# Graph attention: masked scores and one-hots made earlier, node scores and running maxima kept in arrays

**Profile.** The page is one execution under the profiler, slowest core; times in us unless marked ns, Lnnn a source line. Parts: engine busy times, 40 slices in busy tenths (PEclk is TensorE's granted clock), DMA queues, the critical chain, the costliest instruction groups (busy, mean ns, idle before and its releaser), DMA issues. The chain is left out here.

```text
span 8324.4 us, 106106 instructions
## 1 busy us (share of the span) xinstructions
PE 5633.5 (68%) x23206; PEld 3899.8 (47%) x23206; DVE 5815.8 (70%) x15674; ACT 3358.2 (40%) x10637; POOL 6033.9 (72%) x6415
## 2 busy tenths in 40 slices
PE   7779656676666667677667676666655555888885
PEld 4445323343444444444444444444444444676664
DVE  8998678888666666666666665555544444888887
ACT  3334367777455543433233341000001111666665
POOL 5777767776777767777677776777777776766664
PEclk9999988888888889989899997888855656778887
DMA  2112144443222234444444445444433322211111
GB/s 85 59 60 71 58 138 120 120 120 100 75 63 63 63 89 131 119 119 119 139 118 119 119 119 136 117 116 116 116 78 62 62 61 56 52 49 49 49 48 38
DMA packets 631764, 747.82 MB, mean 90 GB/s; under 512 B 256917, under 2 KB 490025, under 8 KB 631001
## 3 DMA queue, kind: packets, MB, share of 16 engines
q0 software_dynamic: 239264, 571.34, 24.1%
q1 hardware_dynamic: 391592, 169.55, 8.1%
q10 hardware_dynamic: 272, 0.14, 0.0%
HBM read 615.74 MB, written 124.77 MB: 89 GB/s over the span
## 5 line engine op out<-in xcount | busy, mean ns | idle before, releaser
L958 DVE TENSOR_TENSOR acc<-acc,ps 128x256 f32 (+3 forms) x4704 | 1762.9, 375 | 1539.2 <-PE ps L2002 1230.7
L1284 POOL DMA_INDIRECT rows<-table_gcn,index_dst x1976 | 1882.2, 953 | 672.1 <-issue 568.2
L2002 PE MATMUL ps<-rows,hot 128*128 128x256 f32 (+2 forms) x5536 | 1514.5, 409 | 1230.9 <-DMA rows<-table_gcn,index_dst 469.9
L2002 PEld LDWEIGHTS ps<-rows,hot 128*128 128x128 f32 x5536 | 1104.6, 246 | 1629.8 <-issue 713.5
L1895 ACT ACTIVATE ut<-u,fld 128x128 f16<-128x128 f16 x1568 | 541.8, 392 | 1533.3 <-DVE u L1943 1530.3
L1284 POOL DMA_INDIRECT rows<-table_gat,index_dst x830 | 783.1, 944 | 378.6 <-issue 241.6
L1284 POOL DMA_INDIRECT rows<-table_mean,index_src x782 | 739.4, 945 | 249.5 <-issue 234.1
L1284 POOL DMA_INDIRECT rows<-table_lin,index_dst x782 | 738.0, 944 | 246.9 <-issue 235.6
L1248 PE MATMUL ps<-prod,hot 128*128 128x257 f32 x1568 | 587.3, 489 | 369.0 <-DVE acc L958 198.5
L1986 PE MATMUL ps<-prod,ut 128*128 128x392 f16 x3136 | 750.3, 368 | 0.3 <-ACT ut L1895 0.3
L1284 POOL DMA_INDIRECT hot_v<-table_gcn,index_dst x576 | 547.9, 951 | 175.4 <-issue 164.5
(11 more groups left out here) (447 smaller groups left out, 11241.1 us busy)
## 6 DMA issues: line engine op xcount, KB each, us to landing
fld<-dst_rows SPq DMA_DIRECT2D x98, 544.0 KB
rows<-table_gcn,index_dst POOLq DMA_INDIRECT x1976
table_gcn<-acc SPq DMA_DIRECT2D x147, 128.0 KB
fld<-left_rows SPq DMA_DIRECT2D x147, 128.0 KB
pay<-dst_rows SPq DMA_DIRECT2D x832, 1.0 KB
rows<-table_gat,index_dst POOLq DMA_INDIRECT x830
rows<-table_lin,index_dst POOLq DMA_INDIRECT x782
rows<-table_mean,index_src POOLq DMA_INDIRECT x782
```

The costliest lines, as they stand in the source:

```text
L958: c.nc.vector.tensor_tensor(to, to, product, ALU.add).then_inc(c.added.sem, 1)
L1284: pool.indirect_dma_start(to(q, j), None, table, bass.IndirectOffsetOnAxis(ap=c.idx[k][:, t:t + 1], axis=0)).then_inc(c.gathered[q % per]. ...
L2002: pe.matmul(c.ps[:, bank(q, j), 0:used], c.hot[:, r % 2, j, :], row_of(c, s, r, j, used), start=True, stop=True).then_inc(c.mm.sem, 1)
```

**Starting point.**

| what | value |
|---|---|
| time, median of 3 runs | 8326.5 us (8325.91 to 8328.99) |
| span of the profiled execution | 8324.4 us |
| busy share: PE, DVE, ACT, POOL | 68%, 70%, 40%, 72% |
| attention: DVE additions L2509, x1664 | 393.0 us, 278 ns each |
| attention: POOL gathers L1284, x830 | 783.1 us, 944 ns each |
| attention: four flips of a block (PE L2572) | 0.63 us in the row that starts at 7507.86 |

**Task.**

```python
a_src = jnp.einsum('nhc,hc->nh', xs, att_src)
a_dst = jnp.einsum('nhc,hc->nh', xd, att_dst)
e = jax.nn.leaky_relu(a_src[src] + a_dst[dst], NEG_SLOPE)
m = jax.ops.segment_max(e, dst, num_segments=N)
ee = jnp.exp(e - m[dst])
denom = jax.ops.segment_sum(ee, dst, num_segments=N)
alpha = ee / (denom[dst] + 1e-16)
msg = xs[src] * alpha[:, :, None]
out = jax.ops.segment_sum(msg, dst, num_segments=N)
```

**Patch.** On ScalarE the group that is masked is q + 2 and no longer q + 1; two of its four blocks stand ahead of the exponential of group q, two behind it, with the copy of the transposed one-hots of q + 1 between. The waits of `masked` on the flips keep their form. On VectorE the one-hots of q + 3 are made behind the fourth addition (before: those of q + 2 at the head of the group). The node scores with and without the penalty of a new node lie in arrays made once ahead of the loop, in the room of weights that are used up; the running maximum runs through an array of 13 groups. That takes out two small copies, one addition, one more copy and the clamp to zero of each group. TensorE's order is unchanged; the look-up reads the arrays.

```diff
@@ scalar @@
+                    if q:
+                        act.wait_ge(m.scaled.sem, q * 4 + m.scaled.n)
...
             def body(i, r):
                 q = RING * i + r
-                if nxt(i, r):
-                    for b in range(3):
-                        masked(*nxt(i, r), b)
+                early = 2 if q + 2 < AG - 1 else 0
+                if nxt(i, r, 2):
+                    for b in range(early):
+                        masked(*nxt(i, r, 2), b)
                 act.wait_ge(m.scored.sem, q + (m.scored.n + 1))
                 nc.scalar.activation(weight8, s.z[:, :, :], ACT.Exp).then_inc(m.powered.sem, 1)
                 nc.scalar.activation(heads(s.wt)[:, :, :, CH], s.z[:, :, :], ACT.Exp).then_inc(m.kept.sem, 1)
                 if nxt(i, r):
-                    masked(*nxt(i, r), 3)
-
                     turned(*nxt(i, r))
+                if nxt(i, r, 2):
+                    for b in range(early, 4):
+                        masked(*nxt(i, r, 2), b)
+                if nxt(i, r):
                     factor(*nxt(i, r))
@@ vector @@
-            def node_scores(i, r):
-
-                q = RING * i + r
-                nc.vector.tensor_copy(s.nt8[:, :, 0:2], s.nt_of[:, at(q, G8, 0, G8), :])
-                st(nc.vector.tensor_copy(s.top[:, r % 2, 0, :], s.top[:, 1 - r % 2, G8, :]))
...
                 elif step == 1:
-                    st(nc.vector.tensor_tensor(ou[:, 0], top[:, 0:G8, :], pen.unsqueeze(2).broadcast_to([P, G8, HEADS]),
-                                               ALU.add))
-                    st(nc.vector.tensor_tensor(ou[:, 1], top[:, 1:G8 + 1, :], ad, ALU.add))
+                    st(nc.vector.tensor_tensor(ends, old_and_new(q), fields_of(q)[:, 0:2, :], ALU.add))
                 elif step == 2:
-                    st(nc.vector.tensor_tensor(ou[:, 0], ou[:, 0], ad, ALU.add))
+                    st(nc.vector.scalar_tensor_tensor(ends, ends, SLOPE, ends, ALU.mult, ALU.max))
                 elif step == 3:
-                    st(nc.vector.scalar_tensor_tensor(ou, ou, SLOPE, ou, ALU.mult, ALU.max))
-                else:
-                    st(nc.vector.tensor_copy(s.nt8[:, :, 2:4], ou[:, 1]))
...
-                st(nc.vector.tensor_tensor(z, z, e8[:, :, 2:4], ALU.subtract)).wait()
-
-                nc.vector.tensor_scalar(z, z, 0.0, None, ALU.min).then_inc(m.scored.sem, 1)
+                nc.vector.tensor_tensor(z, z, e8[:, :, 2:4], ALU.subtract).then_inc(m.scored.sem, 1)
...
-                if nxt(i, r, 2):
-                    hot(*nxt(i, r, 2))
                 weigh(i, r)
                 if nxt(i, r):
                     chunk_max(*nxt(i, r), 1)
-                    node_scores(*nxt(i, r))
                     chunk_max(*nxt(i, r), 2)
                     chunk_max(*nxt(i, r), 3)
                 bins = load_bins(c, mybir.EngineType.DVE, "dst", q)
 
                 for j in range(G8):
-                    if nxt(i, r) and j < 5:
+                    if nxt(i, r) and j < 4:
                         running_max(*nxt(i, r), j)
                     add(q, r, j, bins[j])
+                    if nxt(i, r, 3) and j == 3:
+                        hot(*nxt(i, r, 3))
```

More of the change, by code:

```diff
@@ L75 @@
 SEGT = 5
+TOPS = 13
+NODES_APART = 80
 assert LEFT * P + P <= SPLIT
@@ L2116, in slots_dve @@
     st(v.memset(s.nt[:, NT:NB, :], 0.0))
-    st(v.memset(s.top[:, :, :, :], NEG)).wait()
+    st(v.memset(s.top[:, :, :], NEG)).wait()
 def slots_pe(c, s, pe):
@@ L2357, in attend, with node_fields, old_and_new @@
     heads = lambda ap: ap.rearrange("p j (h u) -> p j h u", h=HEADS)
+    def node_fields(first_, last_):
+        part = int(first_ >= NODES_APART)
+        return s.node_fields[part][:, first_ - part * NODES_APART:last_ - part * NODES_APART, :, :, :]
+    node_groups = ((0, AG // 2), (AG // 2, NODES_APART), (NODES_APART, AG))
+    fields_of = lambda q: node_fields(q, q + 1)[:, 0, :, :, :].rearrange("p k t a -> p k (t a)")
+    def old_and_new(q):
+        t = q % TOPS * G8
+        of = s.top[:, t:t + G8, :]
+        return bass.AP(of.tensor, of.offset, [list(of.ap[0]), [HEADS, 2], [1, G8 * HEADS]])
     with nc.Block() as block:
@@ L2410, in _ @@
                     act.wait_ge(m.listed.sem, m.listed.n + 2)
-                    last = nc.scalar.activation(s.nt_of[:, b * half:(b + 1) * half, a], c.ps[:, listed_in(a, b), 0:half],
-                                                ACT.Copy)
+                    for of, to in node_groups[b:2 * b + 1]:
+                        scores = c.ps[:, listed_in(a, b), of * G8 - b * half:to * G8 - b * half]
+                        last = nc.scalar.activation(node_fields(of, to)[:, :, 1, :, a],
+                                                    scores.rearrange("p (g t) -> p g t", t=G8), ACT.Copy)
             last.then_inc(m.listed.sem, 1)
@@ L2417, in _ @@
             factor(0, 0)
+            for b in range(4):
+                masked(0, 1, b)
             written_out(AG, body, RING)
@@ L2444, in chunk_max @@
                                         AX.X, ALU.max).then_inc(m.reduced.sem, 1)
-            def node_scores(i, r):
-                q = RING * i + r
-                nc.vector.tensor_copy(s.nt8[:, :, 0:2], s.nt_of[:, at(q, G8, 0, G8), :])
-                st(nc.vector.tensor_copy(s.top[:, r % 2, 0, :], s.top[:, 1 - r % 2, G8, :]))
             def running_max(i, r, step):
                 q = RING * i + r
-                top, ou, ad = s.top[:, r % 2, :, :], s.ou[:, :, :, :], s.nt8[:, :, 0:2]
+                t = q % TOPS * G8
@@ L2457, in running_max @@
                 pen = s.new_bin[:, at(q, G8, 0, G8)]
+                ends = fields_of(q)[:, 0:3:2, :]
                 st.wait()
                 if step == 0:
+                    if q and t == 0:
+                        st(nc.vector.tensor_copy(s.top[:, 0, :], s.top[:, TOPS * G8, :])).wait()
                     dve.wait_ge(m.reduced.sem, q * 4 + (m.reduced.n + 4))
                     for a in range(HEADS):
-                        st(nc.vector.tensor_tensor_scan(top[:, 1:G8 + 1, a], pen, s.mx8[:, :, a], top[:, 0, a:a + 1],
-                                                        ALU.add, ALU.max))
+                        st(nc.vector.tensor_tensor_scan(s.top[:, t + 1:t + G8 + 1, a], pen, s.mx8[:, :, a],
+                                                        s.top[:, t, a:a + 1], ALU.add, ALU.max))
@@ L2470, in running_max @@
                 elif step == 3:
-                    st(nc.vector.scalar_tensor_tensor(ou, ou, SLOPE, ou, ALU.mult, ALU.max))
-                else:
-                    st(nc.vector.tensor_copy(s.nt8[:, :, 2:4], ou[:, 1]))
                     if not first(q):
                         dve.wait_ge(m.factored.sem, q + m.factored.n)
-                    nc.vector.tensor_tensor(s.drop[:, :, :], ou[:, 0], ou[:, 1], ALU.subtract).then_inc(m.maxed.sem, 1)
+                    nc.vector.tensor_tensor(s.drop[:, :, :].rearrange("p t a -> p (t a)"), ends[:, 0, :], ends[:, 1, :],
+                                            ALU.subtract).then_inc(m.maxed.sem, 1)
@@ L2514, in body @@
                 q = RING * i + r
-                if r == 0:
-                    st.loop(i, 11 * RING)
-                if nxt(i, r, 2):
-                    hot(*nxt(i, r, 2))
                 weigh(i, r)
@@ L2536, in _ @@
             dve.wait_ge(m.listed.sem, m.listed.n + 3)
-            node_scores(0, 0)
+            for of, to in ((0, NODES_APART), (NODES_APART, AG)):
+                held = node_fields(of, to)
+                pens = s.new_bin[:, of * G8:to * G8].rearrange("p (g t) -> p g t", t=G8)
+                for a in range(HEADS):
+                    st(nc.vector.tensor_tensor(held[:, :, 0, :, a], held[:, :, 1, :, a], pens, ALU.add))
             for b in range(4):
                 chunk_max(0, 0, b)
-            for step in range(5):
+            for step in range(4):
                 running_max(0, 0, step)
             hot(0, 1)
+            hot(0, 2)
             written_out(AG, body, RING)
-            assert st.k == 11 * RING - 8
-            st.c.n += (AG // RING) * 11 * RING - 8
         @block.tensor
@@ L2582, in look_up @@
                     for j in range(4 * b, 4 * b + 4):
-                        last = pe.matmul(c.ps[:, 4, 4 * j:4 * j + 4], s.hot_t[:, j, :], s.nt8[:, j, :],
-                                         start=True, stop=True)
+                        last = pe.matmul(c.ps[:, 4, 4 * j:4 * j + 4], s.hot_t[:, j, :],
+                                         fields_of(q)[:, 1:3, HEADS * j:HEADS * (j + 1)], start=True, stop=True)
                 last.then_inc(m.looked.sem, 1)
@@ L2712, in gnn, with weight @@
         s.st6 = sb("st6", [P, NB, 6])
+        s.all_weights = sb("all_weights", [P, NODES_APART * G8 * 3 * HEADS])
+        lain = [0]
+        def weight(width):
+            lain[0] += width
+            return s.all_weights[:, lain[0] - width:lain[0]]
         fld = s.fld[:, :, :].rearrange("p t w -> p (t w)")
@@ L2747, in gnn @@
```

(12 more changed lines are left out.)

**Estimate beforehand.** VectorE was taken as nearly full in a 10.76 us group, closed by a loop through the look-up. +1.5 + 1.2 - 0.5 = +2.2 us a group, +229 us over 104 groups, plus about 3 us, gave 8560 us (8480 to 8625).

**After the run.** The edit cost 3.0% of the run time.

| kernel | median, us | ratio to before, 95% interval |
|---|---|---|
| before | 8326.2 (8322.63 to 8328.99, 4 runs) | |
| after | 8574.09 (8571.15 to 8575.25, 4 runs) | 1.0296 (1.0281 to 1.0310) |

A forecast was written before the change was run, and what follows sets the result against it.

The forecast's parts named there:

- The exponential's delay: ScalarE: two masked blocks ahead of the exponential wait for flips behind the look-up; the weighting starts 1.5 us later a group.
- The one-hots: VectorE: standing ahead of additions 4 and 5, they enter the loop with 1.22 us; VectorE idles about 1 us for the look-up.
- The removed small work: VectorE, on the loop: copies, one addition and the wait for products save 0.5 us a group; the clamp's 0.2 us is swallowed.
- The sum: Attention stage: +2.2 us a group, +229 us over 104 groups, and about 3 us for the arrays ahead of the loop.
- The way to the other side: Blocks do not wait for flips and one-hots fill TensorE time: 0.7 us off each group, near 8255 us; faster 0.07.
- a lower clock through longer pauses: TensorE: longer pauses could lower its clock and add some time; no size given.

**Why the prediction was right, and which terms were off.**

The main cause of the measured 248 us is one new wait. ScalarE masks the first two score blocks of group q + 2 ahead of the exponential of group q, and those blocks overwrite room that TensorE reads in the flips of group q + 1. TensorE makes these flips only behind the look-up of group q, when the exponential's own input is nearly ready. With the two blocks behind the exponential the kernel took 8384.45 us and not 8574.09; with them ahead of it, but in other room so that they need not wait for these flips, it took 8379.39 us. VectorE's wait for the exponential went from 199 us to 0.9 and to 8.5. The second, smaller cause is that the one-hots no longer cover the look-up: made at the head of a group again, they alone gave 103 us back. With both put right the kernel took 8234.77 us, so the two losses are 339 us together, and the smaller VectorE work of the change had gained about 90.

The Trainium skill, page "TensorE: Matmul & The Clock Gate", section "Architectural detail: the array is 16× 32×32, not 1× 128×128", says that the queues of ScalarE and VectorE are strict FIFO. By that rule, an exponential that is ready cannot pass a masked block that waits. The trace agrees: the exponential at 7705.79 stands directly behind the eight masks of 2.45 us, over 2.7 us after its input.

Point by point:

- The exponential's delay. The prediction said that two blocks stand ahead of it and wait for flips behind the look-up, and that the weighting therefore starts 3.2 to 3.3 us behind the look-up's end, where it was 1.75: +1.5 us a group. The mechanism holds, and so does the size. In the mean over the stage the weighting starts 3.27 us behind the look-up's end, and 1.98 us before the change: +1.3 us. The group of 1.75 us that the prediction read was a quick one; so was its length of 10.76 us, where the mean is 11.21. In the one group after that was read it is 3.62 us, since the flip, taken as 0.5 to 0.6 us, was slow: from the look-up's end at 7702.37 to the first mask at 7703.44 passed 1.07 us, at a granted TensorE clock of 0.50. Measured against an order with no block ahead of the exponential, the two blocks cost more: 190 us (8574.09 less 8384.45), or 1.8 us a group, and 237 us with the one-hots at the head (8471.42 less 8234.77), or 2.3 us. The kernel before already lost part of this to its own masking, as the third point shows.
- The one-hots. The prediction said that their 1.2 us enter the loop, since they stand ahead of the addition that frees the look-up's bank, and that VectorE then idles about 1 us for the look-up. The idle time is 1.30 and 1.42 us in two groups. Moved back to the head, the one-hots give 103 us with the blocks ahead of the exponential (1.0 us a group) and 150 us without them (8384.45 less 8234.77; 1.4 us). The size was about right.
- The removed small work. The prediction counted 0.5 us a group for the copies, the addition and the shorter wait for products, and let the clamp's 0.2 us be swallowed by the wait for the exponential. This is the term that was mis-sized. With the arrays and the shorter list of operations alone the kernel took 8236.72 us: 90 us less than before, 0.87 us a group. In its trace the weighting starts 1.48 us behind the look-up's end, 0.50 us earlier than before, and the rest of a group is 0.34 us shorter. The missed effect, as the trace reads, is that one step fewer in the running maximum lets ScalarE start its masking one addition, 0.5 us, earlier, which brings the exponential forward.
- The sum. +2.2 us a group and 3 us ahead of the loop were forecast; the loop took 2.28 us more in each of 103 intervals. The total of 8560 was 14 us low: some 8 us in the loop, the rest ahead of it. In the loop two small errors cancelled, which is luck: the delay of the weighting came to +1.3 us and not +1.5, the rest of the group to +1.0 us (9.23 to 10.22 from a weighting to the next look-up's end) and not +0.7. The half microsecond that the arrays win ahead of the exponential does not show in the changed kernel, since there the two blocks wait in its place. Ahead of the loop it was 9.7 us and not 3, and from another cause than the arrays; 1.8 us of it had passed in the layers before. From the stage's first copy of node scores to the first weighting it was 19.4 us before, 19.0 us with the arrays alone, 19.6 us with no block ahead of the exponential, and 27.3 us in the changed kernel. So the arrays cost next to nothing there, and 7.7 us belong to the two blocks of group 2, which stand ahead of the first exponential and wait 4.08 us for their gathered rows.
- The way to the other side that was named, that the blocks would not wait for the flips and the one-hots would cost nothing, with 8255 us, did not come true in the changed kernel. The kernel built to have neither loss, with the one-hots at the head and no block ahead, took 8234.77 us.

What stays open: the one-hots inside the additions cost 150 us alone and the two blocks 237 us alone, yet both together 339 us and not 387. The overlap of 47 us was not isolated. The granted TensorE clock may have a part in it: the one-hots inside the additions go with a fall from 0.85 to 0.72 without the blocks, but from 0.77 to 0.73 with them. How far the running maximum's shorter list, and how far the removed instructions, each make up the 90 us was read from the trace and not run apart.

**What to carry to other kernels.**

Work that is moved further ahead must be checked against what frees its buffer, in the order of the engine that frees it: two groups ahead with one buffer meant that each block waited for a read that stands behind the current group's critical step, and in a queue that runs in order everything behind the block waits too. A second room for the block (here unused room of the same buffer) or a place behind the urgent instruction takes the wait away. When an instruction is moved out of a place where it covers another engine's work, as the one-hots covered the look-up, its whole length can enter the loop though no work was added. Change such orders one by one: here a gain of 90 us was buried under two losses that together were 339 us.

**What the runs showed of the hardware.**

TensorE's granted clock was different in kernels that give it the same work, and the length of its pauses alone does not tell which way it goes. The windows view of the attention stage has, behind the busy times of the engines, the granted clock (PEclk), then the DMA share and GB/s. Before, after, and with the arrays alone:

```profile
7089.00:8244.00 1155.00, 938.78 (x5755) 793.17 (x5752) 1027.92 (x3707) 728.37 (x2251) 763.17 (x809) 0.81 0.19 48
```

```profile
7099.00:8489.00 1390.00, 993.06 (x5748) 863.41 (x5748) 974.59 (x3095) 746.42 (x2241) 757.26 (x803) 0.73 0.18 40
```

```profile
7090.00:8158.00 1068.00, 835.35 (x5752) 702.78 (x5752) 977.84 (x3095) 728.43 (x2251) 763.47 (x810) 0.93 0.24 52
```

Nearly the same number of TensorE instructions (5748 to 5755) is busy for 939, 993 and 835 us, as the mean granted clock is 0.81, 0.73 and 0.93. In single rows the two levels, 2.4 and 1.2 GHz, are easy to tell: with the arrays alone a 128x128 transpose between two products shows 0.27 us at the upper one, and after the change 0.42 us at the lower (7709.25 below). A small step can come with more than its own length, where the clock goes up with it. The shortest intervals between two weightings went from 10.82 to 10.19 us with the arrays alone, 0.63 us less, but the mean interval fell by 0.84 us, from 11.21 to 10.37. Of the 103 intervals, 25 had a granted clock of 0.99 or more before, and 62 with the arrays alone.

After the change, a pause of 2.68 us ahead of a flip is followed by the lower level:

```profile
7707.96 0.63 PE L2587 MATMUL ps<-ident,hot_v 128*128 128x128 f32 x4 [2.68 <-DVE mx L2468]
...
7709.25 0.42 PE L2573 MATMUL ps<-ident,fld 128*128 128x128 f32 x1
```

The granted clock was 1.00 from 7707.9 to 7708.6, right behind the pause, and 0.50 from 7709.2 to 7711.8, while TensorE was busy throughout. But the lower level comes without long pauses too. Before the change no pause of TensorE between two weightings was over 1.36 us, and the stage's clock was 0.81. With no block ahead of the exponential, and the one-hots still inside the additions, no pause was over 1.8 us and TensorE sat idle for 1.8 us a group, against 3.9 us in the changed kernel; yet the clock was 0.72, the lowest beside that of the two blocks in other room:

```profile
7093.00:8294.00 1201.00, 1019.04 (x5748) 880.91 (x5748) 966.29 (x3094) 728.27 (x2248) 762.87 (x809) 0.72 0.21 46
```

So here the clock was no higher without the long pause that the two blocks bring. With the one-hots at the head of a group it was: 0.85 without the blocks, 0.77 with them. The prediction had named a lower clock through longer pauses as something that could add to the time. A lower clock did come, 0.73 for 0.81. The kernels with the one-hots inside the additions were granted 0.72 to 0.74, those with the one-hots at the head 0.77 to 0.93, so it goes with their place too; why it does is not shown. How much of the 248 us the clock took was not run apart.
